# A graph network with a slot FFN on one core: the list table written in equal groups, gathers ahead of the overfull path, fourteen buffers for x

## The edit

The number of lists is rounded up to a multiple of 128, and their table is written as 128 groups of 104 lists instead of 13,282 lists in one dimension; the padding at the ends of the edge arrays comes from 128 partitions instead of one. x gets 14 buffers instead of 6, so 14 tiles stay resident between the passes and 35 are read again; six semaphores for each direction keep at most six loads and six stores under way. GpSimd issues the first six gathers of a layer ahead of the overfull path, and no longer waits for the product in that path, whose gathered rows go to a buffer of their own (ynext). The loads of the expert weights move from between the layers to behind the fifth tile of layer 2.

```diff
@@ -24,7 +24,7 @@
 WINDOW = CHUNKS * P
 REACH = 48
 STEP = 8
-ANCHORS = E // STEP + 1
+ANCHORS = -(-(E // STEP + 1) // P) * P
 COLS = 2 + EXTRA
 ZERO_ROW = NPAD
 ROWS = ZERO_ROW + P
@@ -36,7 +36,8 @@
 GROUPS = EC // GROUP
 PEELED = 5
 CLEARS = 4
-XBUFS = 6
+XBUFS = 14
+X_LANES = 6
 RELOADED = T - XBUFS
 STAT_GROUP = 4
 WINDOW_PARTS = ((0, 13), (13, 25), (25, 37), (37, T))
@@ -86,7 +87,7 @@
         ones = sb("ones", [P, P])
         iota_row = sb("iota_row", [P, P])
         tile_base = sb("tile_base", [P, T + 1])
-        pad_edges = sb("pad_edges", [1, 2, WINDOW + P], i32)
+        pad_edges = sb("pad_edges", [P, 2, WINDOW // P + 1], i32)
         WT = [sb("WT1", [P, KC, D]), sb("WT2", [P, KC, D])]
         bias_bc = [sb("bias1", [P, D]), sb("bias2", [P, D])]
         dinv = sb("dinv", [P, TC])
@@ -170,8 +171,8 @@
             "zeros_out", "windows_out", "window_idx_ready", "own_idx_ready",
             "starts_ready", "x_step")}
         s["w_in"] = [sem(f"w_in{b}") for b in range(2)]
-        x_in = [sem(f"x_in{b}") for b in range(XBUFS)]
-        y_out = [sem(f"y_out{b}") for b in range(XBUFS)]
+        x_in = [sem(f"x_in{b}") for b in range(X_LANES)]
+        y_out = [sem(f"y_out{b}") for b in range(X_LANES)]
         windows_in = [sem(f"windows_in{g}") for g in range(len(WINDOW_PARTS))]
 
 
@@ -305,10 +306,9 @@
             def chunk(t, i):
                 pool.wait_ge(O["idx_ready"], nth)
                 pool.sem_inc(O["wait_taken"], 1)
-                pool.indirect_dma_start(rows[:, 0, :], None, table[l][0:ROWS, :],
+                pool.indirect_dma_start(over_rows, None, table[l][0:ROWS, :],
                                         bass.IndirectOffsetOnAxis(ap=over_idx[:, 0:1], axis=0),
                                         bounds_check=bound, oob_is_err=False).then_inc(O["rows_in"], 16)
-                pool.wait_ge(O["summed"], nth)
                 pool.reg_add(nth, nth, 1)
             over_loops(pool, chunk)
 
@@ -318,7 +318,7 @@
                 pe.wait_ge(O["idx_ready"], nth)
                 pe.wait_ge(O["rows_in"], nth16)
                 for h in range(2):
-                    m = pe.matmul(left[:, h, 0:H], over_hot[:, :], rows[:, 0, h * H:(h + 1) * H], start=True, stop=True)
+                    m = pe.matmul(left[:, h, 0:H], over_hot[:, :], over_rows[:, h * H:(h + 1) * H], start=True, stop=True)
                 m.then_inc(O["summed"], 1)
                 pe.reg_add(nth, nth, 1)
                 pe.reg_add(nth16, nth16, 16)
@@ -343,6 +343,7 @@
             "p (b d) -> p b d", b=STAT_GROUP)
         square_dump = logits[:, :, :].rearrange("p t q -> p (t q)")[:, 0:STAT_GROUP * D // 2].bitcast(bf16).rearrange(
             "p (b d) -> p b d", b=STAT_GROUP)
+        over_rows = ynext[:, 0, :]
         loads = list(range(T)) + list(range(RELOADED))
 
         def done_count(k0, n):
@@ -351,7 +352,7 @@
 
         def y_count(b):
 
-            return 16 * len([n for n in range(RELOADED, len(loads)) if n % XBUFS == b])
+            return done_count(b, X_LANES)
 
         def full(i, k, t):
 
@@ -423,19 +424,21 @@
             for pad, row, name in ((src_pad, 1, "src"), (dst_pad, 0, "dst")):
                 sp.dma_start(pad[0:E].rearrange("(p c) -> p c", p=EP),
                              a[name].rearrange("(p c) -> p c", p=EP)).then_inc(s["pads_in"], 16)
-                sp.dma_start(pad[E:EPAD].rearrange("(p c) -> p c", p=1), pad_edges[0:1, row, :]).then_inc(s["pads_in"], 16)
+                sp.dma_start(pad[E:EPAD].rearrange("(p c) -> p c", p=P), pad_edges[:, row, :]).then_inc(s["pads_in"], 16)
             for dst_ap, src_ap in ((sp_c[:, :, :], a["slots"].rearrange("(k p) n q -> p k (n q)", p=P)),
                                    (scale_col, a["scale"].partition_broadcast(P))):
                 sp.dma_start(dst_ap, src_ap).then_inc(s["misc_in"], 16)
 
             def load_x(n):
-                t, b = loads[n], n % XBUFS
+                t, b, lane = loads[n], n % XBUFS, n % X_LANES
+                if n >= X_LANES:
+                    sp.wait_ge(x_in[lane], 16 * (n // X_LANES))
                 if n >= T:
-                    sp.wait_ge(y_out[b], 16 * ((n - T) // XBUFS + 1))
+                    sp.wait_ge(y_out[(n - T) % X_LANES], 16 * ((n - T) // X_LANES + 1))
                 elif n >= XBUFS:
                     sp.wait_ge(s["x_read"], n - XBUFS + 1)
                 rows_n = LAST if t == T - 1 else P
-                sp.dma_start(xbuf[b][0:rows_n, :], a["x"][t * P:t * P + rows_n, :]).then_inc(x_in[b], 16)
+                sp.dma_start(xbuf[b][0:rows_n, :], a["x"][t * P:t * P + rows_n, :]).then_inc(x_in[lane], 16)
             for n in range(XBUFS):
                 load_x(n)
             sp.wait_ge(s["cleared"], CLEARS)
@@ -472,7 +475,7 @@
                 def load_self(t, b):
                     sp.dma_start(self_row[:, b, :], table[l][ds(own_rows + t * P, P), :]).then_inc(S["self_in"][b], 16)
 
-                for b in range(XBUFS if l == 0 else 2):
+                for b in range(X_LANES if l == 0 else 2):
                     sp.wait_ge(*((y_out[b], y_count(b)) if l == 0 else (L[0]["stored"][b], done_count(b, 2))))
                 over_sp(sp, l, *counts)
                 own_rows = sp.value_load(over[0:1, 1:2], min_val=0, max_val=ROWS)
@@ -501,15 +504,14 @@
                         out, src = (table[1], ynext) if l == 0 else (xnew, xs)
                         sp.wait_ge(S["next_ready"], t)
                         sp.dma_start(out[ds((t - 1) * P, P), :], src[:, other, :]).then_inc(S["stored"][other], 16)
-                layer_sweep(sp, step)
-                if l == 0:
-                    for b in range(2):
-                        sp.wait_ge(L[0]["stored"][b], done_count(b, 2))
+
+                def load_experts():
                     for n in range(EXPERTS):
                         sp.dma_start(wdown[:, :, n, :], a["W_down"][n].rearrange("(k p) h -> p k h", p=P)
                                      ).then_inc(F["w_in"], 16)
                     sp.dma_start(bdown[:, :], a["b_down"]).then_inc(F["w_in"], 16)
                     sp.dma_start(bup[:, :], a["b_up"]).then_inc(F["w_in"], 16)
+                layer_sweep(sp, step, load_experts if l == 1 else None)
 
 
             for b in range(2):
@@ -576,7 +578,7 @@
                     pool.indirect_dma_start(windows_i[:, t, :], None, src_windows[:, :],
                                             bass.IndirectOffsetOnAxis(ap=anchor[:, t:t + 1], axis=0),
                                             bounds_check=last_anchor, oob_is_err=False).then_inc(landed, 16)
-            for b in range(XBUFS):
+            for b in range(X_LANES):
                 pool.wait_ge(y_out[b], y_count(b))
             pool.wait_ge(s["zeros_out"], 32)
             pool.wait_ge(s["starts_ready"], 1)
@@ -590,8 +592,6 @@
                 if l == 1:
                     for b in range(2):
                         pool.wait_ge(L[0]["stored"][b], done_count(b, 2))
-
-                over_pool(pool, l, bound, *counts)
 
                 def counters():
                     pool.reg_mov(idx_needed, PEELED + 1)
@@ -620,6 +620,8 @@
                                 rows[:, slot, :], None, table[l][0:ROWS, :],
                                 bass.IndirectOffsetOnAxis(ap=gidx[:, k % 2, slot:slot + 1], axis=0),
                                 bounds_check=bound, oob_is_err=False).then_inc(rows_in[slot], 16)
+                        if known and t == 0 and r == 0:
+                            over_pool(pool, l, bound, *counts)
                 layer_sweep(pool, step, counters)
 
 
@@ -642,13 +644,14 @@
                                ).then_inc(s["w_moved"], 1)
 
             act.wait_ge(s["pads_in"], 64)
-            act.dma_start(src_windows[:, :], bass.AP(src_pad.tensor, 0, [[STEP, ANCHORS], [1, REACH]])
+            act.dma_start(src_windows[:, :].rearrange("(p n) w -> p n w", p=P),
+                          bass.AP(src_pad.tensor, 0, [[STEP * ANCHORS // P, P], [STEP, ANCHORS // P], [1, REACH]])
                           ).then_inc(s["windows_out"], 16)
             steps = 0
             for g, t0 in enumerate(range(0, T, STAT_GROUP)):
                 group = range(t0, min(t0 + STAT_GROUP, T))
                 for t in group:
-                    act.wait_ge(x_in[t % XBUFS], 16 * (t // XBUFS + 1))
+                    act.wait_ge(x_in[t % X_LANES], 16 * (t // X_LANES + 1))
                     act.activation(sum_dump[:, t % STAT_GROUP, :], xbuf[t % XBUFS], ACT.Copy,
                                    accum_out=ssum[:, t:t + 1]).then_inc(s["x_step"], 1)
                 steps += len(group)
@@ -673,10 +676,12 @@
             def store_y(n):
                 m, t, b = n - RELOADED, loads[n], n % XBUFS
                 act.wait_ge(s["y_ready"], m + 1)
-                act.dma_start(table[0][t * P:(t + 1) * P, :], xbuf[b]).then_inc(y_out[b], 16)
+                if m >= X_LANES:
+                    act.wait_ge(y_out[m % X_LANES], 16 * (m // X_LANES))
```

(3 more changed lines are left out.)

## The program it belongs to

```python
def gcn_conv(x, edge_index, W, b, n_nodes):
    src, dst = edge_index + loops
    deg = segment_sum(ones, dst)
    dinv = rsqrt(deg)
    msg = (x @ W.T)[src] * (dinv[src] * dinv[dst])[:, None]
    return segment_sum(msg, dst) + b

x = x + gcn_conv(relu(gcn_conv(layernorm(x), e, W1, b1)), e, W2, b2)
Xn = l2_normalize(layernorm(x));  sp = l2_normalize(slot_params) * scale
logits = Xn . sp                              # (nodes, 8 experts, 4 slots)
Dw = softmax(logits, over nodes);  C = softmax(logits, over the 32 slots)
H = gelu((Dw' Xn) W_down + b_down);  x = x + C (H W_up + b_up)
```

## Where the time went without the edit

| | us |
|---|---|
| median of 3 runs (2892.53 to 2897.97) | 2894.39 |
| the profiled execution, its time | 2888.61 |
| the profiled execution, its span | 2886.9 |
| first gather of layer 1 starts at | 303.44 |
| first gather of layer 2 starts at | 1501.46 |
| PE busy | 2234.2 (77%) |
| VectorE busy | 1735.1 (60%) |
| GpSimd busy, of which the layers' gathers 1762.4 | 1853.2 (64%) |
| mean DMA rate | 305 GB/s |

### One profiled run, no edit

How to read it: one execution, slowest core, us unless ns; L and a number is a source line. 1 busy time by engine, 2 the same in 40 slices (tenths; PEclk the granted TensorE clock), 3 DMA queues, 4 the chain that set the end, 5 groups by cost and what they waited for, 6 DMA issues and landing times.

```text
span 2886.9 us, 27778 instructions
## 1 busy us (share of the span) xinstructions
PE 2234.2 (77%) x8202; PEld 1363.7 (47%) x8203; DVE 1735.1 (60%) x2241; ACT 533.3 (18%) x981; POOL 1853.2 (64%) x1854
## 2 busy tenths in 40 slices
PE   6602578888888888888847888888888888888777
PEld 6601345555555455544524555555555455555234
DVE  7714467666666666666626666666666666665225
ACT  6724011111111111110101111111221111111200
POOL 3133677777777777777727777777777777775000
PEclk9999998999999999998968999999999999999889
DMA  7559799999999999999959999999999999998558
GB/s 241 161 175 357 247 314 323 325 317 317 324 318 324 322 317 328 320 317 317 332 162 335 337 337 337 335 338 335 339 340 342 336 342 338 338 337 297 176 158 353
DMA packets 240951, 881.04 MB, mean 305 GB/s; under 512 B 64142, under 2 KB 64926, under 8 KB 240882
## 3 DMA queue, kind: packets, MB, share of 16 engines
q0 software_dynamic: 143808, 666.65, 65.9%
q1 hardware_dynamic: 69736, 172.79, 16.9%
q10 hardware_dynamic: 27360, 41.02, 4.0%
HBM read 835.53 MB, written 82.00 MB: 318 GB/s over the span
## 4 chain that ended last, share of the span: by engine, by line
PE 34%; DMA 27%; POOL 15%; issue 12%; DVE 9%; ACT 2%; SPq 1%; DVEq 0%; POOLq 0%; ACTq 0%
DMA rows<-table_layer,gidx 17%; PE work L1220 15%; POOL rows L619 14%; PE left L1204 12%; DVE acc L991 5%; DMA table_layer<-xstage 2%; DMA xstage<-in_x 2%; PE left L1255 2%; PE fixed L1178 2%; DMA xs<-in_x 1%; DVE agg L991 1%; ACT logits L663 1%; DMA table_layer<-xs 1%; PE work L1212 1%; DVE agg L1029 1%
## 5 line engine op out<-in xcount | busy, mean ns | idle before, releaser
L619 POOL DMA_INDIRECT rows<-table_layer,gidx x1764 | 1762.4, 999 | 547.6 <-issue 502.8
L1204 PE MATMUL left<-rows,hot 128*128 128x384 f32 x2352 | 969.0, 542 | 380.8 <-DMA rows<-table_layer,gidx 230.2
L991 DVE TENSOR_TENSOR acc<-acc,rows 128x768 f32<-128x768 f32 x980 | 944.7, 964 | 348.4 <-DMA rows<-table_layer,gidx 331.6
L1220 PE MATMUL work<-WT,aggT 128*128 128x384 f32 x2352 | 841.0, 503 | 1.8 <-ACT aggT L715 1.8
L1204 PEld LDWEIGHTS left<-rows,hot 128*128 128x128 f32 x2352 | 451.8, 205 | 716.2 <-DMA rows<-table_layer,gidx 269.0
L1220 PEld LDWEIGHTS work<-WT,aggT 128*128 128x128 f32 x2352 | 469.0, 200 | 342.5 <-issue 52.6
L727 ACT ACTIVATE xsT<-work 128x768 f32<-128x768 f32 x49 | 39.8, 811 | 804.6 <-PE work L1229 804.6
L721 ACT ACTIVATE ynext<-hid,dinv 128x768 f32<-128x768 f32 x49 | 45.8, 935 | 753.6 <-DVE hid L999 753.6
L928 DVE TENSOR_TENSOR pick_col<-slot_of,fixed 128x6 f32<-128x6 f32 x49 | 7.9, 162 | 294.6 <-PE fixed L1178 294.6
L1004 DVE SCALAR_TENSOR_TENSOR xs<-work,dinv,xs 128x768 f32<-128x768 f32 x49 | 49.9, 1018 | 133.2 <-PE work L1220 133.1
L707 ACT ACTIVATE acc<-rows 128x768 f32<-128x768 f32 x98 | 79.4, 810 | 233.4 <-DVE agg L1029 182.9
(11 more groups left out here) (291 smaller groups left out, 1404.5 us busy)
## 6 DMA issues: line engine op xcount, KB each, us to landing
self_row<-table_layer SPq DMA_DIRECT2D x98, 384.0 KB, 6.8
xs<-in_x SPq DMA_DIRECT2D x78, 384.0 KB, 6.9
rows<-table_layer,gidx POOLq DMA_INDIRECT x1764, 5.6
xstage<-in_x SPq DMA_DIRECT2D x61, 384.0 KB, 5.9
table_layer<-ynext SPq DMA_DIRECT2D x49, 384.0 KB, 5.1
xnew<-xs SPq DMA_DIRECT2D x49, 384.0 KB, 5.1
rows<-xnew SPq DMA_DIRECT2D x38, 384.0 KB, 3.9
table_layer<-xstage ACTq DMA_DIRECT2D x33, 384.0 KB, 5.2
```

Of the source, the lines that this page charges most:

```text
L619: pool.indirect_dma_start(rows[:, slot, :], None, table[l][0:ROWS, :], bass.IndirectOffsetOnAxis(ap=gidx[:, k % 2, slot:slot + 1], axis=0) ...
L991: dve.tensor_tensor(acc[:, :, 0:H] if n < OWN - 1 else halves(agg[:, :]), acc[:, :, 0:H], halves(row), ALU.add).then_inc(S["added"], 1)
L1204: m = pe.matmul(left[:, h, 0:H], hot[:, b, c, :], rows[:, slot, h * H:(h + 1) * H], start=c == 0, stop=c == LEFT - 1)
L1220: m = pe.matmul(work[:, h, 0:H], aggT[:, kc, :], WT[l][:, kc, h * H:(h + 1) * H], start=kc == 0, stop=kc == KC - 1)
```

## On the chip

The edit saved 2.7% of the run time.

The changed kernel takes 2816.52 us (median of 4 runs, 2814.12 to 2820.22) against 2895.12 us of the kernel before on the same chip (median of 4 runs, 2892.53 to 2897.97): a ratio of 0.9729 with a 95% interval of 0.9713 to 0.9746, 78.6 us less. The profiled execution took 2814.12 us, its span is 2812.4 instead of 2886.9. That is 74.5 us less and not 78.6, since the profiled execution of the kernel before (2888.61 us) was 6.5 us under the median of the others, that of the changed kernel 2.4 under its own.

What follows compares the result with a forecast made beforehand. Before the layers the kernel was taken as held by its DMAs. The terms -40 - 9 + 4 - 9 - 3 + 2 gave -55 us, about 2839 us, range 2822 to 2858.

Steps and rivals of the forecast that it cites:

- Its main cause: Before the layers: the table of lists, left on three DMA engines, holds the first stores of pass 2; removal saves about 40 us.
- The stall: Start of pass 2: first stores take 40.54 us behind the table of lists; equal groups remove about 40 us.
- three of sixteen engines: Start of pass 2: a DMA share of 0.19 at 23 GB/s was read as the table using three of sixteen engines.
- Pass 1, forecast at 0: Pass 1 left as it is: its few waits for x go, but the table's small packets compete with every load.
- Pass 2, forecast at 98.5 us: Pass 2 at nearly 350 GB/s: saved loads give 9 us, stores half done in the slow stretch give back about 4.
- The eight loads saved: Pass 2: fourteen resident tiles save eight loads, 3.1 MB or 9 us.
- The start of layer 1: Layer 1 start: early gathers bring 1 to 2 us, since the second tile needs sums of the first, which wait for self_row.
- Between the layers: At layer 2: ten expert loads no longer go ahead of the overfull path, 9 us less; early gathers add 1 to 2.
- the early gathers by themselves: Start of each layer: gathers issued ahead of the overfull path bring little more, 1 to 2 us at each layer.
- the gathers would slow the path beside them: Start of each layer: write-back and self_row will be slower beside the early gathers; no separate size given.
- The expert loads were to cost 2 us in the loop: Loop of layer 2: the expert loads moved there should cost 2 us.

## Afterwards

### Why the time fell by more than was predicted

The forecast was 2839 us, 2822 to 2858; the kernel took 2816.5. Its main cause was right, two terms of its sum were not: it left pass 1 as it was (it took 8.5 us less), and it took pass 2 at the old DMA rate (the rate rose from 368 to 412 GB/s, which is worth 10.5 us).

**The main cause.** In the kernel before, the DMA that writes the table of 13,282 lists in one dimension was still running when pass 1 was over. The first stores of pass 2, behind it on ScalarE's queue, took 40.5 us, and GpSimd's gathers from the table waited for 48.7; from 160 to 180 us no engine worked. What that queue moved from 150 to 180 us (packets, MB, share of 16 engines), and the first gather from the table:

```profile
q10 hardware_dynamic: 3642, 0.70, 18.9%
```

```profile
187.41 1.07 POOL L576 DMA_INDIRECT rows<-src_windows,ynext  x1 [48.72 <-DMA src_windows<-src_pad]
```

All 3642 packets are under 512 bytes, so they are the table's; no other queue moved anything. In 128 equal groups the table lands 60.7 us after its issue instead of 172, during pass 1. With that alone put into the kernel before, the load of agg (the first load of the overfull path, which waits for the end of pass 2) went out 37 us sooner and the kernel took 2855.9 instead of 2888.1 us; with that alone taken out of the changed kernel it took 2873.5 instead of 2816.5, and with fourteen buffers alone taken back to six 2843.0. So the table is the main part of the 78.6 us and the buffers are the next. The table's 32 and 57 us both hold, as the parts overlap. While the table is late, the stores of pass 2 can't land before about 190 us, whatever pass 1 gained, and the gathers from the table come too late for the shorter pass 2. Whether the count rounded up to 13,312 would do in one dimension as well was not run.

**The stall, forecast at -40 us, came out as forecast** (-37 with the table alone). The forecast that it sat on three of sixteen engines was read from the share of 0.19 only; no view here names the engines, and the share is no exact count of them, as it reads 1.10 from 30 to 60 us in the changed kernel. The Trainium skill, "DMA: Bandwidth & Descriptors", section "Why a DMA increments its semaphore by 16 and not by 1", says that a DMA is split over the largest number of engines, up to 16, that divides the slowest dimension of both sides. As an estimate from that page, 13,282 = 2 x 29 x 229 gives 2 engines and 128 gives 16. The runs agree in kind: 0.19 and 172 us for the one form, 60.7 us for the other, and 36.7 with the table alone changed. Whether 0.19 stands for two engines or three stays open.

**Pass 1, forecast at 0, gave 8.5 us.** This is the first step that failed: "Pass 1 I leave as it is", a term put at nothing. It ended at 127.1 us before and at 118.6 after. The forecast read ScalarE's 46.48 busy of 50 us as almost full and set its last waits against the table's packets. But with six buffers every load waits for ScalarE's second reading of the tile six before it (SyncE waited 77.7 of the 88 us from 30 to 118 for that), ScalarE waits for the load in turn, and TensorE and VectorE, whose counting takes turns with the weights that ScalarE moves, were held up with it: TensorE was busy for 44.5 of 50 us before and for 50.0 after. The buffers did this: the changed kernel with six buffers ended pass 1 at 125.9, with the old table and fourteen buffers at 118.3. Fourteen buffers with at most three loads under way ended it at 124.9. The packets of the table cost pass 1 nothing that shows: 126.2 with the table alone changed, 127.1 before.

**Pass 2, forecast at 98.5 us from first store to end, took 88.0.** This is the second step that failed. The eight loads saved were counted rightly, but the rate was taken as that of before, nearly 350 GB/s over the whole stretch. With the same bytes at 365 instead of 412 GB/s the 88.0 us would be an estimated 99. The middle of pass 2 by stretch (length, engines, clock, DMA share, GB/s), before and after:

```profile
200.00:240.00 40.00, 3.15 (x4) 1.00 (x4) 17.09 (x30) 16.79 (x17) 30.85 (x31) 1.00 1.00 368
```

```profile
150.00:210.00 60.00, 4.68 (x6) 1.50 (x6) 29.12 (x52) 31.95 (x32) 39.97 (x38) 1.00 1.03 412
```

The share of busy DMA time is about 1 in both, which looked like a limit, and yet the rate rose from 368 to 412 GB/s. It did not come from the table: with the new table and six buffers it was 361, with the old table and fourteen buffers 413. With fourteen buffers and three transfers each way it was 388. So 24 of the gained 51 GB/s go with the number of transfers that may be under way. The other 27 stay in part open: six buffers allow six in all, as three each way do, but there a load has to wait until the store of its own buffer has landed. By rate and median times to landing (loads 5.7, 6.1 and 9.2 us, stores 5.5, 6.4 and 11.8) an estimated 5, 6 and 11 transfers were really under way at 361, 388 and 412 GB/s. The Trainium skill, "Perfetto Trace Analysis", section "Identifying the Most-Contended Engine", says that for DMAs the busy share misleads and that the utilization of the memory should be taken in its place; the two rows above agree that the share hides a difference in rate.

These two terms, 8.5 and 10.5 us, are the 19 us by which the forecast of pass 2's end (245.5) missed the measured 226.5, and nearly the whole of the error: by the traces the kernel gained 74.5 us, where the sum of the forecast had 55.

**The start of layer 1 was forecast 1 to 2 us shorter and is 1.8 us longer.** From the load of agg to the second tile's first gather it took 36.4 us before and 38.2 after. The second tile does wait for the sums of the first, as forecast, and they wait for self_row, the tile's own rows, which are loaded behind the overfull path. What was not foreseen is that a new wait ends last: VectorE's index work, behind the gathers from the lists, ends at 232.2 us, 5.7 us behind the end of pass 2, and the overfull path can't pass it. With six buffers, where pass 2 ends later than the index work, the same stretch takes 33.5 us. So 4.7 us of what pass 2 gained are held here, 3.8 of them between the load of agg and the next load of the path (5.9 us against 2.1). In layer 2, which has no such work, the stretch is 33.6.

**Between the layers 9 us and a little more were forecast, and 11.7 us came.** From the last scaling of layer 1 to the second tile of layer 2 it was 50.4 us and is 38.7. With the expert loads put back between the layers it was 51.0, with the gathers put back behind the overfull path 41.5. The forecast of 1 to 2 us a layer for the early gathers by themselves was low: by the traces 1.8 in layer 1 and 2.8 in layer 2, and 9 us in the medians for both (2825.5 against 2816.5), of which about 4 stay open. That the gathers would slow the path beside them was right: in layer 2 self_row is loaded 20.9 us behind the load of agg, before it was 17.3.

**The expert loads were to cost 2 us in the loop and cost none that shows.** SyncE's queue in the timeline of the changed kernel shows where they go out:

```profile
1547.18 19.43 SPq L510 DMA_DIRECT2D WT<-in_W_down  x8
1566.65 2.90 SPq L512 DMA_DIRECT2D bdown<-in_b_down  x1
1569.60 0.28 SPq L513 DMA_DIRECT2D bup<-in_b_up  x1
```

From the second tile to the last gather layer 2 takes 1124.0 us in the kernel before, 1124.0 in the changed one, and 1124.1 with the expert loads alone put back between the layers, though SyncE's issues took 22.7 us there.

### What to carry to other kernels

- When a big DMA with thousands of pieces runs beside other transfers, look at the DMA share after the others are done. A low, level share (here 0.19 for 50 us) while everything waits points to a transfer that isn't spread. Here 128 equal groups in place of 13,282 lists in one dimension mended it.
- A DMA share of 1 doesn't prove that the rate is at its limit. Compare the GB/s with those of other stretches, and try more transfers under way before you cost a stretch by bytes over its present rate.
- When one wait falls, look for the chain that ran beside it. Here the index work ended 13.9 us ahead of the end of pass 2 with six buffers, and 5.7 us behind it with fourteen.

### What the runs showed of the hardware

- Loads and stores of 0.393 MB in equal parts moved 358 to 368 GB/s with six buffers, 388 with fourteen buffers and three transfers each way, and 412 to 413 with six each way, all at a DMA share of 0.98 to 1.03. At 412 GB/s a store took 11.6 us to land (median) instead of 5.2: the single transfer is slower, the sum faster.
- 2.5 MB in lists of 192 bytes, DRAM to DRAM, took 172 us in one dimension of 13,282, the last 50 at 23 GB/s with almost nothing beside it. In 128 groups of 104 they took 37 to 38 us beside the loads of six buffers and 60.7 beside those of fourteen.
- The same ten DMA issues on SyncE's queue took 8.5 us when no gather was issued, 13.8 us beside six indirect gathers, and 22.7 us within the gathers of layer 2. So an issue's time isn't a constant of the queue.
